# Feed-forward units placed between the parts of the next sequences' attention

**Profile.** The page is one execution under the profiler, slowest core; times in us unless marked ns, Lnnn a source line. Parts: engine busy times, 40 slices in busy tenths (PEclk is TensorE's granted clock), DMA queues, the critical chain, the costliest instruction groups (busy, mean ns, idle before and its releaser), DMA issues.

```text
span 437.4 us, 7028 instructions
## 1 busy us (share of the span) xinstructions
PE 423.8 (97%) x1882; PEld 292.6 (67%) x1882; DVE 217.2 (50%) x946; ACT 241.0 (55%) x770; POOL 114.3 (26%) x126
## 2 busy tenths in 40 slices
PE   5799999999999999999999999999999999999995
PEld 2345555555555555567888888888888888888884
DVE  5698898989898989968700060000520001400004
ACT  1588888888888888844333343333433333433332
POOL 5566656666666666202000000000000000000002
PEclk9699999999999999999999999999999999999999
DMA  6673010101010101404400020000020000200002
GB/s 195 208 200 82 1 48 0 48 0 48 0 48 0 48 0 50 144 1 145 144 1 0 1 96 0 1 0 1 3 93 0 0 0 0 96 1 0 1 0 96
DMA packets 11553, 19.72 MB, mean 45 GB/s; under 512 B 1808, under 2 KB 3984, under 8 KB 11408
## 3 DMA queue, kind: packets, MB, share of 16 engines
q1 hardware_dynamic: 10816, 19.41, 13.8%
q10 hardware_dynamic: 720, 0.10, 0.1%
HBM read 15.31 MB, written 4.19 MB: 45 GB/s over the span
## 4 chain that ended last, share of the span: by engine, by line
PE 54%; DVE 1%; issue 0%
PE bank L911 27%; PE bank L171 27%; PE bank L146 1%; DVE x_all L861 0%; DVE ffn L856 0%
## 5 line engine op out<-in xcount | busy, mean ns | idle before, releaser
L821 ACT ACTIVATE hidden<-bank,bias 128x512 f16<-128x512 f32 x64 | 44.0, 687 | 143.9 <-PE bank L171 139.7
L446 ACT ACTIVATE probs<-probs,minus_max 128x128 f32<-128x128 f32 x256 | 98.9, 389 | 13.8 <-DVE minus_max L531 13.7
L171 PE MATMUL bank<-x_t,w_hi 128*128 128x512 f32 x256 | 100.7, 393 | 0.3 <-PEq L212 0.3
L911 PE MATMUL bank<-w_hi,hidden 128*128 128x512 f32 x256 | 100.5, 393 | 0.0
L171 PE MATMUL bank<-x_t,w_lo 128*128 128x512 f32 x256 | 100.4, 392 | 0.0
L911 PE MATMUL bank<-w_lo,hidden 128*128 128x512 f32 x256 | 99.8, 390 | 0.0
L155 DVE CAST x_t<-bank 128x1024 fp32r<-128x1024 f16 x4 | 4.9, 1223 | 130.5 <-PE bank L171 130.5
L667 PE MATMUL bank<-k_diag,q_t 128*128 128x512 f32 x128 | 65.9, 641 | 2.3 <-DVE k_diag L560 2.3
L813 POOL TENSOR_TENSOR x_all<-ffn_gated,x_all 128x512 f32<-128x512 f32 x2 | 3.0, 1518 | 225.9 <-ACT ffn_gated L841 225.9
L531 DVE CUSTOM_DVE_ANT_0 probs<-bank,causal 128x128 f32<-128x128 f32 x256 | 57.9, 286 | 4.4 <-issue 3.6
L710 PE MATMUL bank<-w_out,mixed_t 128*128 128x512 f32 x128 | 57.5, 592 | 0.0
(11 more groups left out here) (73 smaller groups left out, 442.1 us busy)
## 6 DMA issues: line engine op xcount, KB each, us to landing
w_raw<-in_w_t SPq DMA_DIRECT2D x16, 512.0 KB, 3.7
x_all<-in_x SPq DMA_DIRECT2D x16, 256.0 KB, 2.6
out<-x_all SPq DMA_DIRECT2D x16, 256.0 KB, 2.1
ctx_all<-in_ctx SPq DMA_DIRECT2D x16, 64.0 KB, 2.6
w_out<-in_w_out_t SPq DMA_DIRECT2D x1, 1024.0 KB, 8.6
norm_w<-in_q_norm_w SPq DMA_DIRECT2D x1, 256.0 KB, 3.3
bias<-in_bias SPq DMA_DIRECT2D x1, 256.0 KB, 4.9
norm_w<-in_k_norm_w ACTq DMA_DIRECT2D x1, 64.0 KB, 4.6
```

Source lines behind the costliest of these rows:

```text
L171: last = nc.tensor.matmul(ps_hidden[f % 2][:, :], half[:, k * F + f * P:k * F + (f + 1) * P], x_t[:, k, :], start=(k == 0 and half is w0_h ...
L446: nc.scalar.activation(row, row, ACT.Exp, bias=minus_max[:, c.u, h:h + 1], scale=-1.0, accum_out=prob_sum[:, c.u, h:h + 1]).then_inc(exped, 1)
L821: nc.scalar.activation(hidden16[:, f % 2, :], ps_hidden[f % 2][:, :], ACT.Gelu, bias=bias0[:, f:f + 1]).then_inc(hidden_rounded, 1)
L911: last = nc.tensor.matmul(ps_out[t][:, :], hidden[f % 3][:, t * P:(t + 1) * P], half[:, f * D:(f + 1) * D], start=(f == 0 and half is w1_h ...
```

**Starting point.**

| what | value |
|---|---|
| time, median of 3 | 439.45 us |
| the profiled execution: its own time, its span | not recorded apart, 437.4 us |
| PE (TensorE) busy | 423.8 us, 97% |
| ACT (ScalarE) busy | 241.0 us, 55% |
| DVE (VectorE) busy | 217.2 us, 50% |
| POOL (GpSimd) busy | 114.3 us, 26% |
| read from and written to memory | 15.31 and 4.19 MB |

**Reference program.**

```python
def _L0_xattn_ref(q, k, v, q_norm_w, k_norm_w, w_out):
    q = _rms_norm(q, q_norm_w)
    k = _rms_norm(k, k_norm_w)
    ...
    q = q * cos + _rotate_half(q) * sin
    k = k * cos + _rotate_half(k) * sin
    qg = q.reshape(B, N_KV_HEADS, g, T, hd)
    scores = jnp.einsum('bgnqd,bgkd->bgnqk', qg, k) * scale
    scores = jnp.where(causal, scores, jnp.asarray(-1e+30, scores.dtype))
    attn = jax.nn.softmax(scores, axis=-1)
    out = jnp.einsum('bgnqk,bgkd->bgnqd', attn, v)
    ...
    return out @ w_out.T

def _L0_ffn_ref(x, W0, bias0, W1, bias1):
    X = x.reshape(-1, H).astype(jnp.float16)
    D = jnp.dot(X.astype(jnp.float32), W0.T) + bias0
    D = jax.nn.gelu(D, approximate=False).astype(jnp.float16)
    E = jnp.dot(D.astype(jnp.float32), W1.T) + bias1
    return E.astype(jnp.float16).reshape(B, L, H)
x = x + jnp.tanh(g_xattn[0]) * _L0_xattn_ref(_layernorm(x, axis=-1), ctx_512, ctx_512, ...)
x = x + jnp.tanh(g_ffn[0]) * _L0_ffn_ref(_layernorm(x, axis=-1), ...)
```

**Patch.** The two stages become one program of 17 slots with eight places each. A slot holds the front of one sequence and the back of the one before; from place 38 on (place 6 of slot 4) each place also holds one unit of feed-forward work: a first product of eight matmuls, or a quarter of the second product of one sequence. A group has 32 units, and 30 units follow after the last slot. Hidden values of all chunks are kept, and two banks serve the feed-forward work. The scores become sixteen products on 32 rows each, into one bank per key head. The softmax is divided by GpSimd before the transposes. The split first weights are written to memory and fetched again for each group through a ring of four; ScalarE makes their upper part. The second weights are cast on GpSimd. Sequences pass through a ring of ten.

```diff
+WARM_UP = 6
+PLACES = 8
+FIRST_PLACE = TILES * PLACES + 6
+UNITS = FC + TILES * TILES
+LAST_PLACE = FIRST_PLACE + FFN_GROUPS * UNITS
+X_RING = 10
+W0_RING = 4
+W1_RING = 3
+STAGED = 8
+H16_RING = 3
...
+W0_CASTS = {-1: range(0, 2), 0: range(2, 8), 1: range(8, 11), 2: range(11, 14), 3: range(14, 16)}
+W0_SUBS = {0: range(0, 5), 1: range(5, 9), 2: range(9, 13), 3: range(13, 16)}
+W1_SPLITS = {4: range(0, 4), 5: range(4, 10), 6: range(10, 16)}
...
+def first_unit(place):
+    n = place - FIRST_PLACE
+    return (n // UNITS, n % UNITS) if 0 <= n < FFN_GROUPS * UNITS and n % UNITS < FC else None
+def second_unit(place):
+    n = place - FIRST_PLACE
+    if not 0 <= n < FFN_GROUPS * UNITS or n % UNITS < FC:
+        return None
+    m = n % UNITS - FC
+    return n // UNITS, m // TILES, m % TILES
...
+        ps_scores = banks[:GROUPS]
+        ps_mixed, ps_proj = banks[4:6]
+        ps_ffn = banks[6:]
...
+            def load_w0(f):
+                after(sp, w0_stored[f % STAGED], 16 * (f // STAGED))
+                sp.dma_start(w0_stage[:, f % STAGED, D:2 * D].rearrange("p (k j) -> p k j", j=P), w0_chunks[f, :, :, :])\
+                    .then_inc(w0_raw_landed[f % STAGED], 16)
+            def store_w0(f):
+                sp.wait_ge(w0_split, f + 1)
+                sp.dma_start(w0_split_out[f, :, :], w0_stage[:, f % STAGED, :]).then_inc(w0_stored[f % STAGED], 16)
+            def fetch_w0(group, f):
+                if group == 0:
+                    sp.wait_ge(w0_stored[f % STAGED], 16 * (f // STAGED) + 16)
+                after(sp, hidden_summed, FC * group + f - W0_RING + 1)
+                sp.dma_start(w0_ring[:, f % W0_RING, :].bitcast(FP32), w0_split_out[f, :, :])\
+                    .then_inc(w0_landed[f % W0_RING], 16)
...
+            for f in range(FC):
+                store_w0(f)
+                if f >= 2 and f - 2 + STAGED < FC:
+                    load_w0(f - 2 + STAGED)
+                if f % 2 and 4 + f // 2 < X_RING:
+                    load(4 + f // 2)
...
+            def scale_probs(s, g):
+                pool.wait_ge(inverted, 2 * s + g // 2 + 1)
+                rows = probs[:, g * D:(g + 1) * D].rearrange("p (n k) -> p n k", k=P)
+                nc.gpsimd.tensor_tensor(rows, rows, inv_sum[:, g * PER_GROUP:(g + 1) * PER_GROUP].unsqueeze(2)
+                                        .to_broadcast([P, PER_GROUP, P]), ALU.mult).then_inc(scaled, 1)
...
+            for s in range(SEQS + 1):
+                w1_chunks = W1_SPLITS.get(s, ())
+                if s + 1 < SEQS:
+                    rope(s + 1)
+                for c in w1_chunks[0:2]:
+                    cast_w1(c)
+                if s < SEQS:
+                    scale_probs(s, 0)
+                    scale_probs(s, 1)
+                if s + 2 < SEQS:
+                    inverse_root(s + 2)
+                if s and s % TILES == 0:
+                    x2_inverse_root(s - 1)
+                if s < SEQS:
+                    scale_probs(s, 2)
+                    scale_probs(s, 3)
...
+            def cast_w0(f):
+                act.wait_ge(w0_raw_landed[f % STAGED], 16 * (f // STAGED) + 16)
+                nc.scalar.activation(w0_stage[:, f % STAGED, 0:D].bitcast(FP32R), w0_stage[:, f % STAGED, D:2 * D],
+                                     ACT.Copy).then_inc(w0_hi_done, 1)
...
+            for s in range(SEQS + 1):
+                place = PLACES * s
+                if s < SEQS:
+                    copy_queries(s)
+                if s:
+                    copy_probs(s - 1, 0)
+                    copy_probs(s - 1, 2)
+                activate(place)
+                if s < SEQS:
+                    if first_unit(place):
+                        load_table(ACT.Exp, 2 * s)
+                    exponentials(s)
+                if first_unit(place + 1):
+                    load_table(ACT.Gelu, 2 * s + 1)
+                for f in W0_CASTS.get(s, ()):
+                    cast_w0(f)
+                for p in range(1, PLACES):
+                    activate(place + p)
+                    for j, behind in x_transposes(s):
+                        if p == behind:
+                            copy_x(j)
+            for place in range(PLACES * (SEQS + 1), LAST_PLACE):
+                activate(place)
...
-            def scores(c, heads):
-                if 0 in heads:
-                    pe.wait_ge(q_copied, c.b + 1)
-                    pe.wait_ge(k_copied, GROUPS * (c.b + 1))
-                for n in heads:
-                    nc.tensor.matmul(ps_scores[n][:, :], q_t[:, c.u, n * P:(n + 1) * P], k_diag[:, c.u, :],
-                                     start=True, stop=True).then_inc(scored, 1)
...
-            def transpose_inv_sum(c):
-                pe.wait_ge(inv_widened, c.b + 1)
-                after(pe, residual_added, c.b)
...
+            def transpose_probs(s):
+                for g in range(GROUPS):
+                    pe.wait_ge(scaled, GROUPS * s + g + 1)
+                    for n in range(PER_GROUP):
+                        h = g * PER_GROUP + n
+                        last = nc.tensor.transpose(ps_scores[g][:, n * P:(n + 1) * P], probs[:, h * P:(h + 1) * P],
+                                                   ident[:, :])
                     last.then_inc(probs_transposed, 1)
+            def scores(s):
+                pe.wait_ge(q_copied, s + 1)
+                pe.wait_ge(k_copied, s + 1)
+                after(pe, probs_copied_act, 2 * s)
+                after(pe, probs_copied_dve, 2 * s)
                 for n in range(PER_GROUP):
                     cols = slice(n * P, (n + 1) * P)
+                    for g in range(GROUPS):
+                        rows = slice(g * HD, (g + 1) * HD)
+                        last = nc.tensor.matmul(ps_scores[g][:, cols], q_t[rows, cols], k_t[rows, :],
+                                                start=True, stop=True)
+                last.then_inc(scored, 1)
...
+            def first_product(group, f):
+                n = group * FC + f
+                if f == 0:
+                    pe.wait_ge(x_copied, TILES * (group + 1))
+                if f < 2:
+                    after(pe, ffn_rounded, TILES * group - 1 + f)
                 else:
+                    pe.wait_ge(hidden_rounded, n - 1)
+                pe.wait_ge(w0_landed[f % W0_RING], 16 * (n // W0_RING) + 16)
+                for k in range(KC):
+                    for half in range(2):
+                        cols = slice(half * D + k * P, half * D + (k + 1) * P)
+                        last = nc.tensor.matmul(ps_ffn[f % 2][:, :], w0_ring[:, f % W0_RING, cols], x_t[:, k, :],
+                                                start=(k == 0 and half == 0), stop=(k == KC - 1 and half == 1))
+                last.then_inc(hidden_summed, 1)
+            def second_product(group, t, quarter):
+                if quarter == 0:
+                    if t < 2:
+                        pe.wait_ge(hidden_rounded, FC * (group + 1) - 1 + t)
+                    else:
+                        pe.wait_ge(ffn_rounded, TILES * group + t - 1)
+                chunks = range(quarter * FC // TILES, (quarter + 1) * FC // TILES)
+                for f in chunks:
+                    if t == 0:
+                        pe.wait_ge(hidden_ready, FC * group + f + 1)
+                        if group == 0:
+                            pe.wait_ge(w1_split, f + 1)
+                    for half in (w1_hi, w1_lo):
+                        last = nc.tensor.matmul(ps_ffn[t % 2][:, :], hidden[:, f, t * P:(t + 1) * P],
+                                                half[:, f * D:(f + 1) * D], start=(f == 0 and half is w1_hi),
+                                                stop=(f == FC - 1 and half is w1_lo))
+                if quarter == TILES - 1:
+                    last.then_inc(tile_summed, 1)
...
+            for s in range(SEQS + 1):
+                place = PLACES * s
+                if s < SEQS:
+                    transpose_qk(s)
+                if s:
+                    transpose_probs(s - 1)
+                unit(place)
+                if s < SEQS:
+                    scores(s)
+                if s:
+                    apply_values(s - 1)
+                unit(place + 1)
+                if s:
+                    project(s - 1)
+                for p in range(2, PLACES):
+                    unit(place + p)
+                    for j, behind in x_transposes(s):
+                        if p == behind:
+                            transpose_x(j)
+            for place in range(PLACES * (SEQS + 1), LAST_PLACE):
+                unit(place)
```

More of the change, by code:

```diff
@@ L61, with x_transposes, x_transposed_before, after @@
 ACT = mybir.ActivationFunctionType
-def build(nc, x, ctx, g_xattn, g_ffn, q_norm_w, k_norm_w, w_out_t, w0_t, bias0_in, w1_t, bias1_in, cos, sin, out):
+W0_CASTS = {-1: range(0, 2), 0: range(2, 8), 1: range(8, 11), 2: range(11, 14), 3: range(14, 16)}
[10 more added lines that the diff above has]
```

(300 more changed lines are left out.)

730 lines of the change are left out of this document (176 added, 554 removed).

**Forecast.** TensorE was taken to bound both halves: 236 us of feed-forward plus 16 x 8 of attention is 364; adding 14 before the first product, 26 idle in the opening and 16 of waits gives 420 us, range 390 to 448.

**After the run.** Slower: a run takes 5.2% more time than it did.

The kernel with the change takes 463.03 us (median; 461.89 to 463.65) against 439.89 us before on the same chip: a ratio of 1.0516, 95% interval 1.0494 to 1.0537. It is slower by 5%; 420 us was forecast, with a range of 390 to 448.

A forecast was written before the change was run, and what follows sets the result against it.

The forecast's parts named there:

- The length of a slot without units: Opening, 4.75 slots without feed-forward units: one sequence's attention chain takes some 13.5 us against 8 of work, 26 us idle.
- 14 us before the first product of all: Start of the kernel: about 14 us pass before TensorE's first product.
- a single set of banks: Opening slots: with one set of banks, one sequence's attention runs as a chain, some 13.5 us against 8 of work.
- The prediction's slow case: Score products do not overlap and first weights return some 15 us late: about 455 us; chance of slower 0.20.
- TensorE's work per sequence: Attention on TensorE: about 8 us per sequence, from 10.9, with sixteen 32-row score products overlapping at about 1.5 us.
- 3.4 us of issue: Attention before the change: four score products with zero-filled keys, which the change removes, cost TensorE about 3.4 us.
- Feed-forward units: Feed-forward layer: 128 units of eight products, unchanged by the diff, take 236 us, 1.85 us a unit.
- Waits in the mixed slots and the end: Slots mixing attention and feed-forward, and the end: 16 us for Gelu, table loads and split first weights going through memory.

**Why the prediction was wrong.**

The main cause of the slowdown is the opening of the new program. Before the first feed-forward product, which came at 108 us, its slots have no other work that TensorE could do while one sequence's attention goes from engine to engine. The fourth sequence's projection ended at 102.5 us, against 66.1 before, and the remaining program won back only 12 of these 36.4 us. With four causes of delay in the opening taken out or cut at once (biases waited for later, the transposes of two normalised residuals put one slot later, two of sixteen chunks of the first weights prepared, 50 products without use in TensorE's waits), the kernel took 434.39 us instead of 463.03: that product came at 80.45 us, and the stretch behind it was almost as before (352.3 against 354.0 us).

**The length of a slot without units: wrong.** The prediction gave such a slot 13.5 us, the chain of sixteen exponentials, two scalings, transposes, copies and scores. With 14 us before the first product of all and 4.75 such slots, 64 us, feed-forward work was to start at 78 us. The first product of all came at 11.9 us, but the slots took 13.3, 24.2, 20.7, 18.3 and 19.5 us, 96 together, and feed-forward work started at 108. That is 30 of the 43 us by which 420 us was missed. Four things were left out of the step:

- The residual, its statistics, its normalisation and the transposes for the feed-forward layer stand in TensorE's program ahead of the next sequence, and TensorE goes through its products in order. It waited 4.1 to 4.4 us for them. With the transposes of two sequences put one slot later, the time fell by 5.4 us. With all feed-forward units left out, two later slots without such transposes took 13.4 and 15.3 us, close to the forecast, and those with them 17.4 to 23.3.
- The clock. TensorE was granted 0.50 of its 2.4 GHz, the level of 1.2 GHz, from 30 to 45 us, and 0.73 between 90 and 105, after waits of several microseconds. With 122 products without use in these waits the kernel took 455.23 us, 7.8 less, and sixteen transposes went from 3.62 to 1.91 us. The Trainium skill, in "TensorE: Matmul & The Clock Gate", part 1, names the same two levels for an idle and a busy engine; the trace agrees, with 1.9 between the two durations.
- ScalarE waited for the feed-forward biases before the first copy of queries, 9.7 us idle, because the two loads (256 and 8 KB) stood behind the weights in the queue. With that wait moved to slot 4 the kernel took 454.11 us, 8.9 less.
- Preparing the first weights on ScalarE and VectorE between a slot's steps. With two of sixteen chunks prepared the kernel took 453.2 us, 9.8 less, but half of that was the biases landing sooner; slots 1 and 2 gave about 4 us.

Taken out together, the four leave slots 1 to 4 at 16.7, 14.8, 13.6 and 15.9 us, nearer the forecast 13.5, against 10.9 for a step of the kernel before. The prediction put that rest down to a single set of banks. The trace shows the wait (scores of the next sequence stand 0.88 to 4.13 us until the last one's probabilities are copied out), but no run gives the scores banks of their own.

**The prediction's slow case: neither of its causes held.** It had the weights come back from memory too late and the score products not overlap, for 455 us. The products did overlap (below). TensorE's wait for fetched weights was 4.1 us in the whole program, and preparing nearly nothing left slots 3 and 4 at 18.2 and 19.2 us.

**TensorE's work per sequence: right.** 8 us were forecast, and a full slot shows 8.1 (23.2 less 15.1 for eight units). The products on 32 rows overlap: sixteen took 1.10 us. The four wide ones, for which the prediction had 3.4 us of issue, took 3.64 in the trace before, from start to next start (35.45 to 37.27 and 38.79 to 40.61 us): a factor of 3.3. The Trainium skill, "TensorE: Matmul & The Clock Gate", "Measured speedup vs the span model", gives 3.07 for four row tiles of 32 rows, at 512 columns; the trace, at 128 columns, comes out somewhat above it.

**Feed-forward units: nearly right.** 236 us were forecast for 128 of them, and the trace has 240 to 243, the first two of them at a low clock (granted 0.66, 5.6 us for the pair).

**Waits in the mixed slots and the end: right in size.** 16 us were forecast. Slots 5 to 15 took 11.9 us more than 11 slots of 23.2 us, and the end 4.3. The largest is slot 5 (28.7 us, where a fetch of first weights was issued behind a load that waited for the split of second weights); the other slots that start with first units were 0.9 to 1.5 us longer, some 0.8 of it TensorE's wait for a Gelu. The stretch behind the first feed-forward product took 354 us where 342 were forecast; the 12 us lie in the units (some 5 to 7) and in the attention, whose last back part fills a 17th slot (some 5 to 7).

**What to carry to other kernels.**

Work that fills gaps pays only where it runs, so price the stretch before the filler starts by itself: as the whole chain from one sequence's start to the next, through every engine and every wait in TensorE's order, and at the clock that an engine with such waits is granted. A program that is full in its middle can lose more in its opening than it gains: here 36.4 us against 12. Load what the first steps wait for ahead of bulk weights, and wait for the rest only where it is used.

**What the runs showed of the hardware that was not expected.**

Work of no use made the kernel faster: 122 products of the identity with itself in TensorE's waits took 7.8 us off the time, since the useful ones behind them ran at the full clock (granted 1.00 in most of the opening, against 0.50 to 0.92 without them). And two loads of biases (256 and 8 KB), issued at 17.3 and 17.8 us behind 4.5 MB of other loads, let ScalarE start its first copy of queries only at 22.3 us.
